# An attention and expert kernel: prologue rearranged, weights of four experts loaded in pieces

**Profiler page.** How to read it: one execution, slowest core, us unless ns; L and a number is a source line. 1 busy time by engine, 2 the same in 40 slices (tenths; PEclk the granted TensorE clock), 3 DMA queues, 4 the chain that set the end, 5 groups by cost and what they waited for, 6 DMA issues and landing times.

```text
span 1062.7 us, 15497 instructions
## 1 busy us (share of the span) xinstructions
PE 965.9 (91%) x4570; PEld 629.9 (59%) x4571; DVE 710.6 (67%) x1412; ACT 484.5 (46%) x752; POOL 570.1 (54%) x439
## 2 busy tenths in 40 slices
PE   2699869999999999999999999999996869999994
PEld 1565535556555556556656556565554658888883
DVE  3888886776786776776776776767787424444442
ACT  0456625545555455555555655654552213233231
POOL 5130016776677676776676676676700235565552
PEclk9899978999999999999999999999998889999998
DMA  6010021121122121221122121221338673333331
GB/s 185 20 46 15 0 94 54 52 74 60 60 67 68 65 74 61 74 71 60 65 80 65 60 85 55 70 75 60 131 142 338 235 295 52 53 52 52 53 51 24
DMA packets 70627, 87.51 MB, mean 82 GB/s; under 512 B 12619, under 2 KB 66828, under 8 KB 68524
## 3 DMA queue, kind: packets, MB, share of 16 engines
q1 hardware_dynamic: 52046, 70.73, 19.0%
q0 software_dynamic: 7488, 10.39, 6.0%
q10 hardware_dynamic: 11038, 5.71, 1.9%
HBM read 50.03 MB, written 36.77 MB: 82 GB/s over the span
## 4 chain that ended last, share of the span: by engine, by line
PE 70%; DVE 7%; issue 4%; DMA 3%; ACT 2%; ACTq 0%; POOL 0%; POOLq 0%; DVEq 0%
PE bPV L1433 20%; PE bM L1353 10%; PE bS L1422 9%; PE bS L1423 8%; DVE mpart L1002 2%; DMA out<-ysb,sidx 2%; PE bG L1543 2%; PE bY L1543 2%; PE bY L1544 2%; PE bY L1545 2%; PE bH L1560 2%; PE bT L1368 2%; ACT PT L780 2%; PE bG L1545 1%; PE bG L1544 1%
## 5 line engine op out<-in xcount | busy, mean ns | idle before, releaser
L1002 DVE TENSOR_REDUCE mpart<-bM 128x1 f32<-128x464 f32 x492 | 295.7, 635 | 126.5 <-PE bM L1353 125.1
L488 POOL TENSOR_TENSOR acc_p<-acc_p,PT 128x1024 f32<-128x1024 f32 x120 | 302.3, 2519 | 104.1 <-ACT PT L780 100.5
L780 ACT ACTIVATE PT<-bS 128x1024 f32<-128x1024 f32 (+1 forms) x240 | 237.6, 997 | 202.0 <-PE bS L1423 173.1
L1433 PE MATMUL bPV<-PT,V 128*64 128x512 f32 x928 | 230.6, 604 | 0.0
L1422 PE MATMUL bS<-QQ,S 128*128 128x512 f32 x464 | 189.8, 409 | 3.2 <-ACT PT L780 0.8
L1353 PE MATMUL bM<-S,QQ 128*128 128x464 f32 x492 | 174.2, 413 | 11.8 <-DVE mpart L1002 6.4
L1423 PE MATMUL bS<-QQ,S 128*128 128x512 f32 x464 | 183.7, 396 | 0.0
L1353 PEld LDWEIGHTS bM<-S,QQ 128*128 128x128 f32 x492 | 84.7, 191 | 95.1 <-DVE mpart L1002 70.3
L492 POOL TENSOR_TENSOR wraw<-wraw,whi 128x256 fp32r<-128x256 f32 x96 | 85.3, 889 | 69.3 <-ACT whi L735 69.3
L1433 PEld LDWEIGHTS bPV<-PT,V 128*64 128x64 f32 x928 | 58.7, 136 | 104.5 <-issue 91.8
L1422 PEld LDWEIGHTS bS<-QQ,S 128*128 128x128 f32 x464 | 87.8, 189 | 55.0 <-issue 26.0
(11 more groups left out here) (244 smaller groups left out, 1437.9 us busy)
## 6 DMA issues: line engine op xcount, KB each, us to landing
W<-wsp_d SPq DMA_DIRECT2D x16, 1536.0 KB, 11.7
wraw<-w SPq DMA_DIRECT2D x96, 128.0 KB, 2.4
wsp_d<-whi SPq DMA_DIRECT2D x96, 128.0 KB, 2.4
wsp_d<-wraw SPq DMA_DIRECT2D x96, 128.0 KB, 1.7
V<-x SPq DMA_DIRECT2D x1, 2048.0 KB, 12.6
xb_d<-xbs SPq DMA_DIRECT2D x16, 128.0 KB, 1.7
x<-xb_d ACTq DMA_DIRECT2D x12, 128.0 KB, 2.0
out<-x ACTq DMA_DIRECT2D x12, 128.0 KB, 1.7
```

The lines of the kernel that those rows point to most:

```text
L488: pool.tensor_tensor(acc_p[:], one, PT[:, q % NPT, :, :], ALU.add).then_inc(sem("z_p"), 1)
L780: act.activation(PT[:, p % NPT, 0:n, :], bS[(w.h + p) % 2][:, 0:n, :], ACT.Exp).then_inc(sem("exp"), 1)
L1002: dve.tensor_reduce(mpart[:, i, g:g + 1], banks[k % len(banks)][:, 0:PIECE], AX, ALU.max)\
L1433: last = pe.matmul(bPV[b * D:(b + 1) * D, 0, :], V[:, c, h * D:(h + 1) * D], PT[:, p % NPT, b, :], start=c < 2, stop=c >= NK - 2, skip_gro ...
```

**Old kernel.**

| what | value |
|---|---|
| median of three runs | 1066.62 us (1066.01 to 1066.67) |
| the profiled execution | 1064.43 us, span 1062.7 us |
| busy, share of the span: TensorE, VectorE, ScalarE, Pool | 91%, 67%, 46%, 54% |
| 20 to 30 us: TensorE, VectorE, ScalarE, Pool busy | 8.36, 5.82, 2.00, 0.30 us |
| 40 to 50 us: the same, granted clock 0.77 | 3.75, 9.39, 1.95, 1.30 us |
| 70 to 80 us: the same, granted clock 1.00 | 9.59, 9.05, 5.45, 3.76 us |
| 100 to 110 us: the same, granted clock 1.00 | 9.63, 9.09, 6.50, 0.00 us |
| 840 to 860 us: TensorE busy, granted clock, DMA share | 15.09 us, 0.94, 1.01 |
| 860 to 880 us: the same | 15.28 us, 0.88, 0.60 |
| 790 to 900 us, median from issue to landing: weights of half an expert | 12.2 us |
| the same: later gathers of a block, later scatters of a block | 3.2 us, 3.7 us |

**Task.**

```python
x = x + attention(ctx, layernorm(x), mask)      # Perceiver style, below
x = x + ffn(layernorm(x), router_w, w13, w2)

xn, ln = LN(ctx) * g_x + b_x, LN(layernorm(x)) * g_l + b_l
q = ln @ Wq.T
kv = concat([xn @ Wkv.T, ln @ Wlkv.T]);  k, v = halves(kv)
qn, kn = rms(q) * qn_g * SCALE, rms(k) * kn_g
out = softmax(where(mask, qn @ kn.T, -max)) @ v
return out @ Wo.T + bo

weights, indices = top_k(softmax(x @ router_w.T), 2)
y_e = (silu(x @ w13_gate[e]) * (x @ w13_up[e])) @ w2[e]
return sum over the two chosen experts of weight * y_e
```

**Modification.** The first four context tiles are loaded and normalised ahead of the other nine. The mask is read in rows of 128 bytes and transposed on TensorE. The scaling of a transposed tile moves from VectorE to ScalarE, the copy of the high keys into `S1` from ScalarE to Pool, and the clear of `S2` is cut into tiles. The statistics of `x` are spread over steps 4 to 8. Small transfers move from ScalarE's queue to SyncE's. The clear of `Q2` moves to Pool, the first query copies stand ahead of the last steps, and the first maxima go by groups of keys, as these become ready. Of the experts' weights, those of 3, 4, 6 and 7 are loaded in pieces of 768 columns, each issued when the one before has landed.

```diff
+def place(v, k):
+
+    return (k % QB, k // QB) if v == 0 else divmod(k, NG)
...
-        FIRST_BANKS = M_BANKS + [bS[i][:, k, :] for i in range(2) for k in range(2)]
+        FIRST_BANKS = [bS[i][:, k, :] for i in range(2) for k in range(2)] + M_BANKS
...
+            sp.wait_ge(sem("mc0"), 2)
+            sp.dma_start(m_u8[0:NC - 1, :], mask[0:(NC - 1) * P].rearrange("(t p) -> t p", p=P)).then_inc(sem("m_in"), 16)
+            sp.dma_start(m_u8[NC - 1:NC, 0:CTX - (NC - 1) * P],
+                         mask[(NC - 1) * P:CTX].rearrange("(a p) -> a p", a=1)).then_inc(sem("m_in"), 16)
...
+            for n, g in enumerate((ln_l_g, ln_l_b)):
+                for k in range(2):
+                    sp.dma_start(cols[:, 4 + 2 * n + k:5 + 2 * n + k], g[k * P:(k + 1) * P].rearrange("(p a) -> p a", a=1))\
+                        .then_inc(sem("cols_l"), 16)
+            for n, g in enumerate((qn_g, kn_g)):
+                for k in range(2):
+                    sp.dma_start(gcol[k * D:(k + 1) * D, n:n + 1], g.rearrange("(p a) -> p a", a=1))\
+                        .then_inc(sem("gq"), 16)
...
             def load_w(e, half):
-                for c in range(0, EW, WPC):
-                    sp.dma_start(W[:, (e + SLOT) % E, half, c:c + WPC].bitcast(F32), wsp_d[e, half, :, c:c + WPC])\
-                        .then_inc(sem(f"we{e}"), 16)
+                sp.dma_start(W[:, (e + SLOT) % E, half, :].bitcast(F32), wsp_d[e, half, :, :])\
+                    .then_inc(sem(f"we{e}"), 16)
+
+            def trickle_w(e):
+
+                n = 0
+                for half in range(2):
+                    for c in range(0, EW, WPC):
+                        sp.dma_start(W[:, (e + SLOT) % E, half, c:c + WPC].bitcast(F32), wsp_d[e, half, :, c:c + WPC])\
+                            .then_inc(sem(f"we{e}"), 16)
+                        n += 16
+                        sp.wait_ge(sem(f"we{e}"), n)
+                sp.sem_inc(sem("w_in"), 1)
...
+            arrived(2)
...
-            load_w(4, 0)
-            load_w(4, 1)
             sp.wait_ge(sem("r_sh"), 4)
-            load_w(3, 0)
-            load_w(3, 1)
+            trickle_w(3)
+            trickle_w(4)
+            arrived(5)
             sp.wait_ge(sem("routed"), 1)
             sp.wait_ge(sem("pad_out"), 16)
             for e in range(6, E):
-                for half in range(2):
-                    load_w(e, half)
-            for e in range(2, E):
-                arrived(e)
+                trickle_w(e)
...
-            pool.memset(S2[D:P, :, :].bitcast(F32), 0.0).then_inc(sem("s20"), 1)
-            pool.wait_ge(sem("s20"), 1)
...
+            def rest_zero(lo, hi):
+
+                pool.memset(S2[D:P, :, lo * P:hi * P].bitcast(F32), 0.0).then_inc(sem("s20"), 1)
...
+            def keys_hi(t):
+
+                pool.wait_ge(sem("s2"), t + 1)
+                pool.tensor_copy(S1[0:D, :, t * P:(t + 1) * P], S2[0:D, :, t * P:(t + 1) * P].bitcast(F32))\
+                    .then_inc(sem("s1"), 1)
...
+            rest_zero(0, 4)
+            pool.wait_ge(sem("s20"), 1)
+            pool.wait_ge(sem("m_in"), 32)
+            pool.tensor_copy(mrow[0:NC, :], m_u8[0:NC, :]).then_inc(sem("mcol"), 1)
...
+                if t + 4 < NK:
+                    rest_zero(t + 4, t + 5)
+                    pool.wait_ge(sem("s20"), t + 2)
...
+                    keys_hi(t - 2)
+                    pool.wait_ge(sem("s1"), t - 1)
+            pool.wait_ge(sem("v_mm"), NK)
+            pool.memset(Q2[D:P, :, :].bitcast(F32), 0.0).then_inc(sem("q20"), 1)
+            pool.wait_ge(sem("q20"), 1)
+            pool.memset(Q2[D:D + 2, :, :].bitcast(F32), 1.0).then_inc(sem("q20"), 1)
+            pool.wait_ge(sem("q20"), 2)
...
-            for n, g in enumerate((qn_g, kn_g)):
-                for k in range(2):
-                    act.dma_start(gcol[k * D:(k + 1) * D, n:n + 1], g.rearrange("(p a) -> p a", a=1))\
-                        .then_inc(sem("gq"), 16)
-            act.dma_start(m_u8[:, 0:NC - 1], mask[0:(NC - 1) * P].rearrange("(t p) -> p t", p=P),
-                          allow_slow_non_contiguous=True).then_inc(sem("m_in"), 16)
-            act.dma_start(m_u8[0:CTX - (NC - 1) * P, NC - 1:NC],
-                          mask[(NC - 1) * P:CTX].rearrange("(p a) -> p a", a=1)).then_inc(sem("m_in"), 16)
...
-            act.wait_ge(sem("bn"), NC)
-            act.activation(sda[:, 0:NC], mvs[:, 0:NC, 1], ACT.Sqrt, bias=eps[:, 0:1]).then_inc(sem("sd_c"), 1)
...
+            def deviations(lo, hi, src, n, name):
+                act.wait_ge(sem("bn"), n)
+                act.activation(sda[:, lo:hi], src, ACT.Sqrt, bias=eps[:, 0:1]).then_inc(sem(name), 1)
+
+            def pro(s, a, b, c, q=0):
+                if a:
+                    act.wait_ge(sem("xT_mm"), s.v + 1)
+                    if not (s.i is None and s.off < 2):
+                        act.wait_ge(sem("v_mm"), s.v - 1)
+                    for k in range(2):
+                        r = P if (k == 0 or a == 'l') else CIN - P
+                        g0 = 0 if a == 'c' else 4
+                        act.activation(xT[0:r, s.par, k, :], bX[s.par][0:r, 0, k * P:(k + 1) * P], ACT.Identity,
+                                       scale=cols[0:r, g0 + k:g0 + k + 1], bias=cols[0:r, g0 + 2 + k:g0 + 3 + k])\
+                            .then_inc(sem("xT"), 1)
...
-                if c:
-                    act.wait_ge(sem("s2"), c_.v + 1)
-                    act.copy(S1[0:D, :, bass.ds(c_.v * P, P)],
-                             S2[0:D, :, bass.ds(c_.v * P, P)].bitcast(F32)).then_inc(sem("s1"), 1)
...
-            def lat_sd():
-                act.wait_ge(sem("bn"), NK)
-                act.activation(sda[:, NC:NK], mvs[:, NC:NK, 1], ACT.Sqrt, bias=eps[:, 0:1]).then_inc(sem("sd_l"), 1)
-                act.wait_ge(sem("v2"), 1)
-                act.activation(sda[:, NC:NK], va[:, NC:NK], ACT.Sqrt, bias=eps[:, 0:1]).then_inc(sem("sd_l"), 1)
-
-            act.wait_ge(sem("s20"), 1)
-            run_steps(act, 2, 4, lambda s: pro(s, 'c', 0))
...
+            lo, hi = CTX_LOADS[0]
+            deviations(lo, hi, mvs[:, lo:hi, 1], hi, "sd_c")
+            act.wait_ge(sem("cols"), 64)
+            for t in range(2):
+                pro(Step(None, t), 'c', 0, 0)
+            deviations(hi, NC, mvs[:, hi:NC, 1], NC, "sd_c")
+            for t in range(2, NC):
+                pro(Step(None, t), 'c', 'c', t >= 4)
+                if t == X_SD_AT:
+                    deviations(NC, NK, mvs[:, NC:NK, 1], NK, "sd_l")
+                if t == X_SD_AT + 1:
+                    act.wait_ge(sem("v2"), 1)
+                    deviations(NC, NK, va[:, NC:NK], NK, "sd_l")
...
-            act.wait_ge(sem("klo"), NK)
-            act.wait_ge(sem("qT"), NT)
-            act.wait_ge(sem("q20"), 1)
...
+            act.wait_ge(sem("v_mm"), NK)
+            act.wait_ge(sem("qT"), QB)
+            q_hi(0, 0, 0)
+            q_hi_1(0, 0, 0)
+            run_steps(act, NK + 2, NK + 4, lambda s: pro(s, 0, 0, 1, 1))
+            run_steps(act, NK + 4, NK + 5, lambda s: pro(s, 0, 0, 0, 1))
...
+            def spread(lo, hi):
+                link(dve.reciprocal(rsd[:, lo:hi], sda[:, lo:hi]))
+
+            lo, hi = CTX_LOADS[0]
+            dve.wait_ge(sem("ctx_in0"), 16)
+            for t in range(lo, hi):
+                stats(ctxt[:, t, :], t)
+            aggregate(lo, hi)
             dve.wait_ge(sem("sd_c"), 1)
-            link(dve.reciprocal(rsd[:, 0:NC], sda[:, 0:NC]))
+            spread(lo, hi)
 
             def apply(t, kind):
                 src = ctxt[:, t.v, :] if kind == 'c' else V[:, t.v, :]
@@ -891,17 +942,7 @@
                 dve.tensor_scalar(xn[:, t.par, 0:w], src, mvs[:, t.v, 0:1], rsd[:, bass.ds(t.v, 1)],
                                   ALU.subtract, ALU.mult).then_inc(sem("ln"), 1)
 
-            def pro(s, a, ln, b, c):
-                if a:
-                    dve.wait_ge(sem("xT_mm"), s.v + 1)
-                    if not (s.i is None and s.off < 2):
-                        dve.wait_ge(sem("v_mm"), s.v - 1)
-                    for k in range(2):
-                        r = P if (k == 0 or a == 'l') else CIN - P
-                        g0 = 0 if a == 'c' else 4
-                        dve.tensor_scalar(xT[0:r, s.par, k, :], bX[s.par][0:r, 0, k * P:(k + 1) * P],
-                                          cols[0:r, g0 + k:g0 + k + 1], cols[0:r, g0 + 2 + k:g0 + 3 + k],
-                                          ALU.mult, ALU.add).then_inc(sem("xT"), 1)
+            def pro(s, ln, b, c):
                 if ln:
                     apply(s.back(-1), ln)
                 if b:
@@ -939,54 +980,52 @@
                         .then_inc(sem("knat"), 1)
 
             apply(Step(None, 0), 'c')
-
-            dve.wait_ge(sem("m_in"), 32)
-            dve.wait_ge(sem("mc0"), 1)
+            for t in range(2):
+                pro(Step(None, t), 'c', 0, 0)
+            dve.wait_ge(sem("ctx_in1"), 16)
```

(222 more changed lines are left out.)

20 lines of the change are left out of this document (4 added, 16 removed).

**Predicted.** The prediction took VectorE together with TensorE to bound the prologue, and transfers the start of the experts. Prologue and first maxima 21 us plus experts 10 us made 31 us, so 1036 us, range 1024 to 1050.

**Effect.** Run time went down by 1.8%.

The changed kernel takes 1047.29 us (median of four runs, 1045.68 to 1048.39) where the kernel before takes 1066.32 us beside it: 0.982 of it, 95% interval 0.9803 to 0.9837, so 19.0 us less. The profiled executions have spans of 1062.7 and 1045.2 us, 17.5 us apart. The table reads start times of the same event from both timelines; its last column says what each stretch gave.

The account below looks back on a forecast made before the run.

Parts of the forecast that it names:

- start: Start of the prologue: four tiles ahead and fewer transfer issues on ScalarE take off 5 us.
- context steps: The 13 prologue context steps, limited by VectorE: 13 x 0.8 us of scalings comes out, 9 us counted, stop's latencies included.
- steps of `x`: The 16 later prologue steps: VectorE loses two scalings in each, but TensorE is some 95% busy, so only 3 us.
- first maxima: First maxima, which waited 5.03 us for query copies and clears: operands ready earlier, 4 us gained.
- experts: Start of the experts: loading in pieces removes most of 13 us on a slow scatter and gather; 10 us counted.
- strongest way to a loss: Expert weights: at 7 us a piece, 32 pieces last 224 us, TensorE waits, about 1085 us; chance of slower 0.04.

**Why the time was in the range, and why its terms were not.**

The forecast was 1036 us (1024 to 1050) from 31 us of gain; measured were 1047.29 us and 19.0 us. The direction and both places were right, but the terms were not: start 5, context steps 9, steps of `x` 3, first maxima 4 and experts 10 us, against 9.8, 3.4, -2.9, 0.8 and 7.3 us (the last from the first block to the end). So the gain came from the start and the experts. That the sum stayed in the range is in part luck: the start gave 4.8 us more than its term, and the other four together 17.4 us less.

- **Main cause of the missing gain: the order on ScalarE.** The forecast took VectorE's 0.8 us of scaling in each step as time of the step. The change did take it off VectorE, but put it on ScalarE ahead of the square and the key copy of older tiles, which VectorE needs next. From 20 to 112 us VectorE then waited 14.1 us for squares, in place of the scalings. With only the scalings of all but two tiles put back on VectorE the kernel took 1047.39 us, the same; with them left on ScalarE but behind square and key copy it took 1036.11 us, 11.2 us less. So outside the steps that carry statistics the steps were set by a chain that goes back and forth between two engines in program order, not by VectorE's work. That the last number equals the forecast is no proof of the forecast's terms.
- **The start was under-sized** at 5 us; it gave 9.8. The forecast put about 11 of the 20.3 us that TensorE's transposes waited at the start, and 7 at the stop for the statistics of `x`. The trace before has both waits at the start (16.73 and 3.55 us), and the first transposes came at 7.47 instead of 16.73 us. By the traces two parts of the change were needed for this: ScalarE's table load, held back by its transfers, came at 4.37 instead of 14.30 us, and VectorE had the statistics that come first at 6.36 instead of 12.02 us, as they are of four tiles and no longer of 13. No run here has one of the two alone.
- **The context steps** gave 3.4 of the 9 us that were counted for the scalings and the stop for the statistics of `x`. The stop (9.4 us from tile 7 to 8, where other steps take 3.1) went, but with three or four statistics in a step VectorE is busy 9.64 of 10 us from 30 to 40 us, and those steps take 3.6 us. Putting work into gaps gains only what the gaps hold. Some of that busy time is new: normalising a context tile took 619 ns on the average in place of 365 (last section), an estimated 2.8 us over 11 tiles.
- **The steps of `x`** were to gain 3 us because TensorE was some 95% busy, and lost 2.9. With the scalings back on VectorE they took 57.75 us, against 59.34 in the changed kernel and 56.42 before; the rest of the loss is not separated. The busy share was no floor: with the order turned they take 52.0 us (3.5 a step), 4.4 less than before, and TensorE is busy 9.97 of 10 us.
- **The first maxima** gave 0.8 of 4 us. Their queries and keys were ready sooner, but the clears of the query operands, now on Pool, stood behind the last key copy in Pool's program, and TensorE waited 3.20 us for them. With the key copies back on ScalarE the first matmul came 2.4 us sooner, behind prologue steps that ended at the same time. The forecast had the key copies off the path once on Pool; that held in the steps, but not at the end.
- **The experts** gave 7.3 of 10 us. Loading the weights in pieces was to take most of 13 us off one scatter (10.28 us) and one gather (9.70 us) that ran beside whole halves; they became 4.13 and 4.14 us, and by the seventh block 13.3 us were gained. Missed was that the same bytes still have to pass: while pieces trickle (to 935 us) the next 16 blocks take 5.5 us each instead of 5.1 and give 7.0 us back. With whole halves again those blocks took 81.1 us in place of 88.3, and the kernel 1055.44 us. The forecast's strongest way to a loss was a piece that takes 7 us rather than 3 to 4, so that TensorE waits for the last experts (1085 us, a sum that it does not work out). It did not come: expert 3 was complete at 850.6 us and the last one, three experts or 24 pieces later, at 935.2 us, which is 3.5 us a piece, and the trace shows no wait of TensorE for weights.

The 1.1 us that got lost between the first maxima and the end of attention stay open. On the chain of waits a gather took 9.57 us beside whole halves, 4.14 to 4.93 us beside pieces; the median gather of the kernel before took 2.8 us from 875 to 935 us, where no weights were loaded. The Trainium skill, in "DMA: Bandwidth & Descriptors" (section "Issuing engines are not separate DMA queues"), says that transfers issued by different engines run on the same 16 DMA engines and interleave. By that rule Pool's gathers and scatters share with SyncE's weights whatever the queue, and the traces agree.

**What to carry to other kernels.**

Before counting work moved off a busy engine as time, follow one step's results from engine to engine, and look at what stands ahead of them in the program of the engine that receives the work. Where an engine works through its program in order, put first what is ready first: here the square and the key copy of older tiles ahead of the scaling of a new one, 11 us for a swap of lines. Pieces in place of one large load move contention from the path to where there is slack, but the bytes remain, so look at the whole stretch in which they trickle. And before idle time of a row is split between two places, look up when its single waits begin: both waits of the 20.3 us lay at the start.

**What the runs showed of the hardware.**

- VectorE's normalising of a context tile (128x192, one instruction) took 364 ns before and 710 ns on the average in the steps from 20 us on of the changed kernel, where most of them begin behind an instruction of Pool. In the same run it took 0.38 us at 12.51 us, where Pool did nothing. Timeline of the changed kernel (start us, us, instruction):

```profile
32.35 0.72 POOL L487 TENSOR_TENSOR xbs<-V,bob 128x256 f32<-128x256 f32 x1
...
32.40 0.79 DVE L942 TENSOR_SCALAR xn<-ctxt,mvs,rsd 128x192 f32<-128x192 f32 x1
```

The instruction begins 0.05 us behind Pool's and ends 0.12 us behind it. In the kernel with the scalings back on VectorE one begins (at 29.53 us) as one Pool instruction ends and 0.11 us ahead of the next, a copy of 0.73 us, and takes 0.36 us; four others of that run, 0.11 to 0.20 us ahead of such a copy, take 0.36 to 0.37. The Trainium skill, in "SBUF — State Buffer" (section "Who interferes with whom"), says that VectorE in some modes and Pool share a pair of ports, and that the one to issue second is fully blocked until the first is done. The traces agree in that VectorE's takes 0.4 us more in the first case and nothing more in the second; one that begins only 0.06 us ahead of Pool's copy takes 0.78 us. If all its 364 ns came behind Pool's instruction it would have ended 0.36 us behind it and not 0.12; but spans on Pool are rough. What this costs the kernel no run here separates: with the key copies off Pool the mean was still 662 ns, as most of these instructions of Pool are another one (`xbs`, as above).
- The issue of the second transfer of the mask, behind the one that read it element by element, held ScalarE's queue for 4.47 us, where its other issues took 0.5 to 0.7 us each.
